# Query and key products from half contractions on two row halves, layer norm statistics moved, sigmoid on ScalarE

### What does this kernel compute?

```python
mod = (_silu(L0_c) @ L0_wmod).reshape(8, 6, 1, -1)
sa, ca, ga, sb, cb, gb = (mod[:, n] for n in range(6))       # ga, gb: sign * max(|.|, 0.25)
h = _layernorm(x) * (1 + ca) + sa
# attention, d = 8, heads = 16
xh = h.reshape(B, T, d, 16)
q = einsum('btqh,qdh->btdh', xh, w_q).reshape(B, T, D)       # k and v likewise
q, k = _rope(q), _rope(k)      # pairs (2i, 2i+1): r1 = x1*cos - x2*sin, r2 = x1*sin + x2*cos
attn = softmax(where(causal, einsum('bqd,bkd->bqk', q, k) * gamma, -inf))
x = x + ga * einsum('bqt,btd->bqd', attn, v)
h = _layernorm(x) * (1 + cb) + sb
logits = h @ gate_w;  topk_ids = argmax(logits);  scores = sigmoid(max(logits))
shared = (silu(h @ shared_gate_w) * (h @ shared_up_w)) @ shared_down_w
xs = h * scores                # each token through its own expert
routed = (silu(xs @ routed_gate_w[e]) * (xs @ routed_up_w[e])) @ routed_down_w[e]
x = x + gb * (shared + routed)
```

### Which lines change?

The four q and k products become sums over half of the rows. The features of `normed` are written even ones first, then odd ones, so partitions 0 to 63 of `ht` hold the even features and 64 to 127 the odd ones. Each head has features of one parity alone, so the even outputs of q need rows 0 to 63 alone and the odd outputs rows 64 to 127. Product p0 (of q) takes rows 0 to 63 and p1 takes rows 64 to 127, both with 128 output columns (each value twice, for the two members of its rotary pair) into a bank each, in two pieces of 256 tokens; p2 and p3 are the same for k. The tables of cosines and sines are loaded with their rows in the new order. On VectorE the statistics of the first layer norm for batches 2 to 4 are made in step 0 and for batches 5 to 7 in step 1, `rope_part(b, 3)` follows soon after `rope_part(b, 2)`, and the two operations of the sigmoid are gone; ScalarE makes it as 0.5 + 0.5 tanh(x/2). The first loads of q, k and v weights are split in halves on two queues.

```diff
+HALF = D // 2
+def halves(ap):
+    return ap.rearrange("p (i two) -> p two i", two=2)
 Q_USES = in_order(lambda b: [
-    ("p3", b), ("pv", b), ("down", b - 3), ("s0", b - 2), ("p0", b + 1), ("p1", b + 1),
-    ("s1", b - 2), ("p2", b + 1), ("s2", b - 2), ("s3", b - 2)])
+    ("pv", b), ("down", b - 3), ("s0", b - 2), ("p0", b + 1), ("p1", b + 1),
+    ("s1", b - 2), ("p2", b + 1), ("p3", b + 1), ("s2", b - 2), ("s3", b - 2)])
...
         w_v_full = sb("w_v_full", [P, D])
-        w_qk = sb("w_qk", [P, 4, D])
+        w_qk = sb("w_qk", [P, 2, D])
         w_value = sb("w_value", [P, 2, D])
...
+        def mean_var_of(b, n):
+            return mean_var[:, NB if n else b.k]
         def layer_norm_turn(b, n):
...
         block = ctx.enter_context(nc.Block())
+        def load_weight_rows(engine, m):
+            for n, w in enumerate((w_q, w_k, w_v)):
+                engine.dma_start(w_rep[m * HALF:(m + 1) * HALF, n],
+                                 w.rearrange("q d h -> q (d h)").unsqueeze(1).broadcast_to([HEAD_D, HEADS // 2, D])
+                                 ).then_inc(s_weights, 16)
...
-            for n, w in enumerate((w_q, w_k, w_v)):
-                sp.dma_start(w_rep[:, n],
-                             w.rearrange("q d h -> q (d h)").unsqueeze(1).broadcast_to([HEAD_D, HEADS, D])
-                             ).then_inc(s_weights, 16)
-            sp.dma_start(tab[:, 0:C_COS], table[:, 0:C_COS]).then_inc(s_table, 16)
+            load_weight_rows(sp, 0)
+            rows_2i = table.rearrange("(i two) n -> two i n", two=2)
+            sp.dma_start(tab[:, 0:C_HEAD], table[:, 0:C_HEAD]).then_inc(s_table, 16)
+            sp.dma_start(tab[:, C_HEAD:C_COS], rows_2i[:, :, C_HEAD:C_COS]).then_inc(s_table, 16)
             sp.dma_start(sel_sb[:, :, :], sel).then_inc(s_sel, 16)
-            sp.dma_start(tab[:, C_COS:], table[:, C_COS:]).then_inc(s_angles, 16)
+            sp.dma_start(tab[0:HALF, C_COS:C_REV], rows_2i[0, :, C_COS:C_REV]).then_inc(s_angles, 16)
+            sp.dma_start(tab[HALF:P, C_COS:C_SIN], rows_2i[1, :, C_SIN:C_REV]).then_inc(s_angles, 16)
+            sp.dma_start(tab[HALF:P, C_SIN:C_REV], rows_2i[1, :, C_COS:C_SIN]).then_inc(s_angles, 16)
+            sp.dma_start(tab[:, C_REV:], table[:, C_REV:]).then_inc(s_angles, 16)
             sp.dma_start(w_router[:, :], gate_w).then_inc(s_router, 16)
...
             pool.wait_ge(pool_consts, 1)
-            pool.wait_ge(s_table, 16)
+            pool.wait_ge(s_table, 32)
             for made, column in ((ident_b, C_ID), (upper_b, C_UP), (mask_b, C_MASK)):
...
-                pool.wait_ge(aggr_done, layer_norm_turn(b, n))
-                nc.gpsimd.tensor_scalar(var_eps[:, n], mean_var[:, n, :, 1], EPS, None, ALU.add).then_inc(eps_done, 1)
+                pool.wait_ge(aggr_done[n], b.count(1, 1))
+                if n == 0 and b.k > 0:
+                    pool.wait_ge(norm1_done, b.count(1, 0))
+                nc.gpsimd.tensor_scalar(var_eps[:, n], mean_var_of(b, n)[:, :, 1], EPS, None, ALU.add).then_inc(eps_done, 1)
                 pool.wait_ge(eps_done, layer_norm_turn(b, n))
...
             for n, part in enumerate((0, 1, 3, 4)):
-                nc.tensor.matmul(BR[:, n * NB:(n + 1) * NB], wmod_sb[:, part * D:(part + 1) * D], c_silu[:, :],
-                                 start=True, stop=True)
+                of_part = wmod_sb[:, part * D:(part + 1) * D]
+                for m in range(2) if n < 2 else ():
+                    nc.tensor.matmul(BR[m * HALF:(m + 1) * HALF, n * NB:(n + 1) * NB], of_part[:, m::2], c_silu[:, :],
+                                     start=True, stop=True)
+                if n >= 2:
+                    nc.tensor.matmul(BR[:, n * NB:(n + 1) * NB], of_part, c_silu[:, :], start=True, stop=True)
             for n, part in enumerate((2, 5)):
...
                     read_out("n1", b)
-                to, full = product_bank(f"p{n}", b)
-                nc.tensor.matmul(to[:, :], w_qk[:, n], ht[:, b.k % 2], start=True, stop=True).then_inc(full, 1)
+                banks = [product_bank(f"p{2 * n + m}", b) for m in range(2)]
+                for part in range(2):
+                    cols = slice(part * T // 2, (part + 1) * T // 2)
+                    for m, (to, full) in enumerate(banks):
+                        rows = slice(m * HALF, (m + 1) * HALF)
+                        last = nc.tensor.matmul(to[:, cols], w_qk[rows, n], ht[rows, b.k % 2, cols], start=True, stop=True)
+                        if part:
+                            last.then_inc(full, 1)
...
                     probs_turned(b + -1, 3)
-                if in_range(b, NB):
-                    project(b, 3)
                 if in_range(b + -1, NB):
...
                     project(b + 1, 0)
-                    project(b + 1, 1)
                 if in_range(b, NB):
...
                 if in_range(b + 1, NB):
-                    project(b + 1, 2)
+                    project(b + 1, 1)
                 if in_range(b, NB):
...
         def _(act):
+            load_weight_rows(act, 1)
             act.wait_ge(s_cond, 32)
...
-            def sigmoid_exp(b):
+            def score_of(b):
                 act.wait_ge(top_done, b.count(1, 1))
-                nc.scalar.activation(top_exp[:, b.k % 2], top_logit[:, b.k % 2], ACT.Exp, scale=-1.0).then_inc(sig_exp, 1)
+                if b.k == 0:
+                    act.wait_ge(consts_made, CONSTS)
+                nc.scalar.activation(top_exp[:, b.k % 2], top_logit[:, b.k % 2], ACT.Tanh, scale=0.5).then_inc(sig_tanh, 1)
+                act.wait_ge(sig_tanh, b.count(1, 1))
+                nc.scalar.activation(score[:, b.k % 2], top_exp[:, b.k % 2], ACT.Identity, bias=half_col[:, :], scale=0.5
+                                     ).then_inc(score_done, 1)
...
                 if in_range(b + -2, NB):
-                    sigmoid_exp(b + -2)
+                    score_of(b + -2)
                 if in_range(b, NB):
...
                     dve.wait_ge(x2_done, b.count(1, 1))
+                if n == 0 and b.k >= 1:
+                    dve.wait_ge(aggr_done[0], b.count(1, 0))
                 for j in range(TILES):
                     last = V.bn_stats(stats[:, n, j], tok[:, b.k, j, C_BASE:C_BASE + D])
-                last.then_inc(stat_done, 1)
-                dve.wait_ge(stat_done, layer_norm_turn(b, n))
+                last.then_inc(stat_done[n], 1)
+                dve.wait_ge(stat_done[n], b.count(1, 1))
                 for j in range(TILES):
-                    last = V.bn_aggr(mean_var[:, n, j], stats[:, n, j])
-                last.then_inc(aggr_done, 1)
+                    last = V.bn_aggr(mean_var_of(b, n)[:, j], stats[:, n, j])
+                last.then_inc(aggr_done[n], 1)
...
-            dve.wait_ge(s_weights, 16 * 3)
-            dve.wait_ge(s_table, 16)
+            dve.wait_ge(s_weights, 16 * 6)
+            dve.wait_ge(s_table, 32)
             head = tab[:, C_HEAD:C_HEAD + D]
-            V.scalar_tensor_tensor(out=w_qk[:, 0], in0=w_rep[:, 0], scalar=GAMMA, in1=head,
-                                   op0=ALU.mult, op1=ALU.mult).then_inc(w_made, 1)
-            V.tensor_tensor(w_qk[:, 2], w_rep[:, 1], head, ALU.mult).then_inc(w_made, 1)
+            for n, scale in ((0, GAMMA), (1, 1.0)):
+                for m in range(2):
+                    rows = slice(m * HALF, (m + 1) * HALF)
+                    V.scalar_tensor_tensor(out=w_qk[rows, n].rearrange("p (twice i) -> p twice i", twice=2),
+                                           in0=halves(w_rep[rows, n])[:, m:m + 1].broadcast_to([HALF, 2, HALF]), scalar=scale,
+                                           in1=halves(head[rows])[:, m:m + 1].broadcast_to([HALF, 2, HALF]),
+                                           op0=ALU.mult, op1=ALU.mult).then_inc(w_made, 1)
             V.tensor_tensor(w_v_full[:, :], w_rep[:, 2], head, ALU.mult).then_inc(w_made, 1)
-            dve.wait_ge(w_made, 3)
-            of_pairs = w_qk[:, :, :].rearrange("p (a two) (i h) -> p a two i h", two=2, h=2)
-            for h in range(2):
-                V.tensor_copy(of_pairs[:, :, 1, :, h], of_pairs[:, :, 0, :, 1 - h]).then_inc(w_made, 1)
...
                 for j in range(TILES):
-                    dest = normed2[:, j] if n else normed[:, b.k % 2, j]
-                    last = V.tensor_scalar(dest, tok[:, b.k, j, C_BASE:C_BASE + D], mean_var[:, n, j, 0:1], rstd[:, n, j:j + 1],
+                    dest = normed2[:, j] if n else normed[:, b.k % 2, j].rearrange("p (two i) -> p i two", two=2)
+                    of = tok[:, b.k, j, C_BASE:C_BASE + D]
+                    last = V.tensor_scalar(dest, of if n else of.rearrange("p (i two) -> p i two", two=2), mean_var_of(b, n)[:, j, 0:1], rstd[:, n, j:j + 1],
                                            ALU.subtract, ALU.mult)
...
                 if b.k == 0 and n == 0:
-                    dve.wait_ge(s_angles, 16)
+                    dve.wait_ge(s_angles, 16 * 4)
```

(33 more changed lines are left out.)

### What did one profiled run look like?

The page is one execution under the profiler, slowest core; times in us unless marked ns, Lnnn a source line. Parts: engine busy times, 40 slices in busy tenths (PEclk is TensorE's granted clock), DMA queues, the critical chain, the costliest instruction groups (busy, mean ns, idle before and its releaser), DMA issues.

```text
span 273.2 us, 5275 instructions
## 1 busy us (share of the span) xinstructions
PE 247.1 (90%) x1540; PEld 193.8 (71%) x1540; DVE 192.9 (71%) x674; ACT 111.5 (41%) x315; POOL 125.3 (46%) x147
## 2 busy tenths in 40 slices
PE   1689999999999999999999879998999999999940
PEld 1425586869779688797788867545999998776730
DVE  2633679899999999998888895662666655755540
ACT  2025545454372464534727142104444444455520
POOL 1331436341323735825444176350466655775570
PEclk9997999999999999999999997999999999999995
DMA  6999999999000110101139033237888899410000
GB/s 158 300 341 349 321 323 348 345 290 294 3 2 1 60 59 29 61 29 59 60 114 310 2 117 136 99 115 251 254 259 276 264 365 315 132 34 9 10 9 4
DMA packets 32535, 44.44 MB, mean 163 GB/s; under 512 B 4140, under 2 KB 27704, under 8 KB 32248
## 3 DMA queue, kind: packets, MB, share of 16 engines
q1 hardware_dynamic: 28920, 35.65, 42.9%
q0 software_dynamic: 3584, 8.42, 8.6%
HBM read 29.14 MB, written 19.11 MB: 177 GB/s over the span
## 4 chain that ended last, share of the span: by engine, by line
PE 60%; DMA 11%; issue 9%; DVE 9%; POOL 6%; ACT 2%; SPq 0%; POOLq 0%; DVEq 0%
PE bank L651 12%; PE bank L740 8%; DMA out<-tok 7%; PE bank L694 7%; PE bank L672 6%; PE bank L752 5%; POOL out L589 4%; PE bank L681 3%; PE bank L875 3%; PE bank L870 2%; PE bank L899 2%; PE bank L712 2%; PE bank L658 2%; PE bank L616 2%; DMA w_gu<-in_L_wmod 1%
## 5 line engine op out<-in xcount | busy, mean ns | idle before, releaser
L589 POOL DMA_INDIRECT out<-tok x48 | 47.4, 987 | 35.9 <-issue 18.5
L543 POOL TENSOR_TENSOR arena<-arena 128x512 f32<-128x512 f32 x16 | 20.3, 1268 | 45.9 <-issue 36.4
L556 POOL DMA_INDIRECT sorted_rows<-tok,pos_all x32 | 32.0, 1001 | 13.9 <-issue 7.3
L651 PE MATMUL bank<-arena,w_qk 128*128 128x512 f32 x64 | 35.6, 666 | 1.1 <-ACT arena L944 0.9
L740 PE MATMUL bank<-ht,w_sgu 128*128 128x256 f32 x128 | 33.3, 386 | 1.6 <-DVE sh_act_t L1249 0.9
L1381 DVE TENSOR_TENSOR tok<-tok,bank 128x256 f32<-128x256 f32 x48 | 20.1, 420 | 20.0 <-ACT tok L1071 14.6
L870 PE MATMUL bank<-tok,w_gu 128*128 128x128 f32 x256 | 33.9, 275 | 0.0
L899 PEld LDWEIGHTS bank<-arena,tok 128*128 128x128 f32 x192 | 26.4, 191 | 10.0 <-issue 9.0
L870 PEld LDWEIGHTS bank<-tok,w_gu 128*128 128x128 f32 x256 | 31.1, 192 | 0.2 <-issue 0.2
L899 PE MATMUL bank<-arena,tok 128*128 128x128 f32 (+1 forms) x192 | 29.5, 276 | 1.6 <-ACT tok L1076 1.1
L1071 ACT ACTIVATE tok<-bank 128x256 f32<-128x256 f32 x48 | 18.5, 385 | 26.5 <-PE bank L870 17.0
(11 more groups left out here) (137 smaller groups left out, 462.3 us busy)
## 6 DMA issues: line engine op xcount, KB each, us to landing
tok<-sorted_rows SPq DMA_DIRECT2D x48, 192.5 KB, 4.1
sorted_rows<-w_gu SPq DMA_DIRECT2D x1, 6352.5 KB, 24.2
w_gu<-in_L_ffn_routed_gate_w SPq DMA_DIRECT2D x4, 1024.0 KB, 13.1
w_gu<-in_L_ffn_routed_up_w SPq DMA_DIRECT2D x4, 1024.0 KB, 12.1
sorted_rows<-sorted_rows SPq DMA_DIRECT2D x16, 192.5 KB
tok<-in_L_attn_x SPq DMA_DIRECT2D x8, 256.0 KB, 5.3
out<-tok POOLq DMA_INDIRECT x48
tab<-in_table SPq DMA_DIRECT2D x1, 528.5 KB, 4.7
```

The lines of the kernel that those rows point to most:

```text
L543: nc.gpsimd.tensor_tensor(qkt[:, b.k % 2, m], rope_parts[:, 2 * m], rope_parts[:, 2 * m + 1], ALU.add).then_inc(rot_done, 1)
L556: nc.gpsimd.indirect_dma_start(out=sorted_rows, out_offset=bass.IndirectOffsetOnAxis(ap=pos_all[:, b.k, j:j + 1], axis=0), in_=tok[:, b.k, ...
L589: nc.gpsimd.indirect_dma_start(out=out_rows, out_offset=bass.IndirectOffsetOnAxis(ap=rows_in[:, o.k % RING, C_NUM:C_NUM + 1].bitcast(I32), ...
L651: nc.tensor.matmul(to[:, :], w_qk[:, n], ht[:, b.k % 2], start=True, stop=True).then_inc(full, 1)
```

### How fast was the old version?

| | |
|---|---|
| median of 3 runs | 275.99 us (275.37 to 276.71) |
| the profiled execution | 274.98 us, span 273.2 us |
| TensorE, busy | 247.1 us (90%) |
| VectorE, busy | 192.9 us (71%) |
| ScalarE, busy | 111.5 us (41%) |
| GpSimd, busy | 125.3 us (46%) |
| mean granted TensorE clock | 0.975 |
| chain that ended last | PE 60%, DMA 11%, issue 9%, DVE 9%, POOL 6%, ACT 2% |

### What was expected?

TensorE was taken to set the pace, busy all 17.85 us of a step. Steps 2 to 6 give 7 us, the start about 2, the two last steps 1, less 1 charged: 9 us saved, 267 us, range 262 to 276.

### Did it help?

Run time went up by 4.0%.

The changed kernel takes 287.23 us (median of 4 runs, 285.94 to 287.44; two more took 286.2 and 289.9 us) against 276.35 us before (4 runs, 275.37 to 277.1): the ratio, over all six, is 1.0399, 95% interval 1.0334 to 1.0465. It is 10.9 us slower, where 9 us less was forecast. The profiled execution took 285.94 us, its span is 284.0 us.

A forecast was written before the change was run, and what follows sets the result against it.

The forecast's parts named there:

- a step loses 1.4 us on TensorE and should take about 16.4 us: Full step, q and k products: halves at once take 1.77 us instead of 3.53, less 0.4 us allowance for array changes.
- VectorE was to fall to about 15.5 us a step: Full step, VectorE: from 17.04 us busy, with 1.25 us of statistics and two sigmoid operations gone, fitting the shorter step.
- The 1 us charged for the moved statistics in steps 0 and 1: Steps 0 and 1: 2.5 us more statistics each before the last rotary product, 1.45 us VectorE idle in step 1; 1 us charged.
- Halving the first three products was to give 2.7 us, about 2 in the end: Start of kernel: first three products, 5.42 us at the lower clock, halved to give 2.7 us; moved statistics leave about 2.
- The strongest way to the other side: the two halves run one after the other: Rival: TensorE keeps 3.53 us a step plus drains, early statistics stretch steps 0 and 1, 278 us; slower overall given 0.10.

### Why was the prediction wrong?

The forecast was 267 us; the measured time is 287.23 us.

**The main cause: a pair of halves starts only when two PSUM banks are empty.** Two products that run at once write two banks, and the kernel has two for this turn. Before the change the first product of q, p0, ran for 0.86 us while VectorE was still emptying the other bank; the timeline of the kernel before shows `sh_act_t`, which does this, beside the products, and in brackets the weight load of the second one waiting for it:

```profile
107.49 1.94 PE L651 MATMUL bank<-arena,w_qk 128*128 128x512 f32 x4
...
107.55 0.42 DVE L1249 SCALAR_TENSOR_TENSOR sh_act_t<-sh_silu,bank 128x256 f32<-128x256 f32 x1
...
108.03 0.19 PEld L651 LDWEIGHTS bank<-arena,w_qk 128*128 128x128 f32 x1 [0.28 <-DVE sh_act_t L1249]
```

The products of k, p2 and p3, each waited for one bank. As pairs they wait for both, and the second bank is emptied by VectorE behind ScalarE's tanh, so TensorE stands still twice a step, 0.33 and 1.16 us in the changed kernel. This was isolated with full contractions in the new places, with the statistics back in their steps and the second GpSimd sum of the rotary parts held back: waiting for both banks ahead of each two products the kernel took 285.83 us, waiting for each product's own bank 278.02 us; steps of 19.30 and 18.08 us, and the last batch's attention output 6.5 us apart, half of the 12.9 us that were lost. With halves in the same places the two waits are as long (0.46 and 0.38 us against 0.46 and 0.34 us). The new order of the banks by itself is not the cause: the kernel that took 278.02 us has the new order and 18.08 us a step, where the kernel before has 17.85 us. Made alone in the kernel before, the new order put the last output 2.5 us later (278.25 us).

**The step that failed first: "a step loses 1.4 us on TensorE and should take about 16.4 us".** The step took 19.64 us. The saving on TensorE is real but was sized too high: two products take 1.14 us instead of 1.77 us, 1.3 us a step, but the matmuls behind each pair take 0.2 us longer, and TensorE's busy time in a step was 0.99 us less with halves than with full contractions in the same places. What failed is the passage from TensorE's time to the step's: the wait for two banks stood in the sum at nothing. I looked at VectorE's busy sum (15.5 us, "which fits") and not at which of its operations each product waits for. The chain of a step before had only TensorE in it because single products covered those waits; pairing took the cover away. With the statistics back and the GpSimd sum later, halves took 283.73 us and full contractions 285.83 us: the halves give back 3.0 us at the last attention output, 0.6 us a step.

**VectorE was to fall to about 15.5 us a step; it was busy for 17.4 us of 19.6 us.** The last rotary product was moved ahead, and so the second GpSimd sum behind it meets other VectorE operations. A product of 0.29 us (`own_rank`, in the routing) took 1.28 to 1.99 us in five steps. With that sum held back by one wait VectorE was busy for 16.02 us in a step, and the last attention output came 2.6 us earlier (284.78 us). So the busy sum was near, and what it left out was this meeting. I had read the move as harmless because the work stays the same.

**The 1 us charged for the moved statistics in steps 0 and 1: the size was off.** The moved statistics stand in front of the last rotary product and, in step 1, of the output of batch 0 and of the rows that TensorE transposes next. With the statistics back alone the kernel took 284.97 us, and the first attention output came 3.6 us earlier, the last one 2.9 us. The idle sum of VectorE in step 1, 1.45 us, said nothing about where the idle time lies.

**Halving the first three products was to give 2.7 us, about 2 in the end: it gave nothing.** With the statistics back and the GpSimd sum later, the first attention output came at 40.67 us with halves and at 39.97 us with full contractions. In the changed kernel the second pair waited 3.42 us for VectorE to empty the banks of the first, and VectorE was late because the statistics of batch 1 waited for tokens whose loads were issued at 9.10 us in place of 6.24 us, behind four more loads of tables. With the tables in two transfers those statistics started at 15.92 us in place of 18.30 us, but the first output came only 0.8 us earlier. The prediction puts the first products at the lower clock. The rows show only their time, and the granted clock from 15 to 20 us in the kernel before is 1.00, so why they took 5.42 us stays open.

**"The strongest way to the other side: the two halves run one after the other" was the wrong rival.** They overlap, 1.14 us for two, and the kernel is slower all the same.

The sum, at the start of the last attention output (153.20 us before, 166.11 us after, 12.9 us): the wait for both banks 6.5 us, moved statistics and the sum on GpSimd together 5.6 us, less 3.0 us for the halves; the other 3.8 us are what is left between the kernel before and the one with full contractions, one bank at a time and both undone. The new order, the new row order, the sigmoid on ScalarE and the loads are still in that kernel, so on balance they are worth no more than this together. Of these 3.8 us, 2.2 us lie before the first output; the loads are shown for 0.8 us, the rest was not taken apart. The trace of that kernel shows one thing more: the normed rows of batches 1 and 2 took 2.14 us each in place of 1.11 us, beside the second GpSimd sum, which was held back only from batch 3 on. How much time that costs was not tried. The starts are from one execution of each kernel. The wait for both banks was measured with full contractions and was not taken away with halves, which run side by side only when both banks are empty.

### What carries over to other kernels?

Before sharing an engine between two half jobs, write down what each whole job waited for: the pair waits for the last of all of them, and what the first one covered comes into the open. A saving on the engine that sets the pace is worth only the distance to the next wait, which is read from the order of events in a step and not from busy sums. When an operation moves on one engine, look at what the engines behind it will now do at that moment, and beside whom.

### What did the runs show of the hardware?

Row halves of the array do run at once, at a price. Two products as eight matmuls of 64 x 256 take 1.14 us against 1.77 us, a half product alone 1.05 us against 0.86 us, and the two full-row transposes behind it 0.42 us against 0.22 us. The Trainium skill, TensorEngine Tiling (Array Packing), section Key Properties, says that changing the tiling mode drains the TensorE; the 0.2 us at each return to full rows fits that, though no row shows the drain itself. The same page of the Trainium skill, section Restrictions and Gotchas, has that different row tiles cannot access the same PSUM bank at the same time; no run here tried one bank for both.

A small VectorE operation can be held for the length of a GpSimd one. In the changed kernel, timeline of one step:

```profile
106.39 1.99 DVE L1265 TENSOR_TENSOR own_rank<-ranks,onehot 128x128 f32<-128x128 f32 x1
...
106.93 1.28 POOL L570 TENSOR_TENSOR arena<-arena 128x512 f32<-128x512 f32 x1
```

The product takes 0.29 us when the sum isn't beside it, as in all eight steps of the kernel before. The Trainium skill, SBUF — State Buffer, section Who interferes with whom, says that a VectorE instruction with two SBUF inputs contends with a GpSimd instruction that reads SBUF; this trace agrees, 1.28 to 1.99 us in five steps. The same section of the Trainium skill says that `tensor_scalar` can contend too, in modes that use two ports; no row shows the mode of one. In the kernel before with the new order alone such an operation took 1.69 us beside the sum, and 0.17 us in other steps.

TensorE's granted clock fell after an idle stretch. In the changed kernel it waited 2.73 us ahead of the transposes at 44.20 us, and the windows around that show the clock fall (columns: window, its length, busy time of PE, PEld, DVE, ACT, POOL, granted clock, DMA share, GB/s):

```profile
40.00:45.00 5.00, 2.27 (x22) 2.06 (x20) 4.90 (x20) 0.61 (x2) 1.26 (x1) 1.00 1.10 356
45.00:50.00 5.00, 4.87 (x19) 2.61 (x18) 4.19 (x18) 1.93 (x6) 2.51 (x4) 0.66 1.10 348
```

From 46 to 49 us it is 0.50, the lower of the two levels, 1.2 in place of 2.4 GHz, and the pair at 45.81 us took 2.08 us where later pairs take 1.14 us. That the idle stretch was the cause was not tried. The first two pairs, at 15.30 and 20.80 us, took 2.08 us too, under a granted clock of 1.00 (15 to 25 us), so there the recorded clock doesn't explain the time.
